# The attention stage of a small transformer on one core: score and projection products in three rounded terms

**Profiler page.** How to read it: one execution, slowest core, us unless ns; L and a number is a source line. 1 busy time by engine, 2 the same in 40 slices (tenths; PEclk the granted TensorE clock), 3 DMA queues, 4 the chain that set the end, 5 groups by cost and what they waited for, 6 DMA issues and landing times. The chain is left out here.

```text
span 869.3 us, 19958 instructions
## 1 busy us (share of the span) xinstructions
PE 782.9 (90%) x5634; PEld 576.2 (66%) x5634; DVE 580.9 (67%) x1454; ACT 468.8 (54%) x1096; POOL 220.9 (25%) x342
## 2 busy tenths in 40 slices
PE   6989545699999992999999999999979999999996
PEld 3769445578888881445454454454438999999996
DVE  1886677288888882355555555555555888888886
ACT  4871444266666661555555655555545555565553
POOL 3451744102222223411111111111121223232232
PEclk9999655599999996899999999999997999999999
DMA  9910233301211124222122222222110111111111
GB/s 178 204 20 2 56 91 88 87 21 42 47 46 46 45 49 95 64 60 78 54 68 68 54 72 64 54 72 63 46 32 11 31 34 27 36 27 36 27 27 36
DMA packets 109183, 49.14 MB, mean 57 GB/s; under 512 B 92855, under 2 KB 108299, under 8 KB 109148
## 3 DMA queue, kind: packets, MB, share of 16 engines
q1 hardware_dynamic: 108548, 48.61, 24.1%
q10 hardware_dynamic: 312, 0.08, 0.1%
q0 software_dynamic: 288, 0.02, 0.0%
HBM read 29.01 MB, written 13.37 MB: 49 GB/s over the span
## 5 line engine op out<-in xcount | busy, mean ns | idle before, releaser
L1372 ACT ACTIVATE attn<-at_scores 96x768 f32<-96x768 f32 x128 | 96.4, 802 | 38.1 <-PE at_scores L1296 38.1
L104 POOL TENSOR_TENSOR ln_variance<-ln_power,norm_consts 96x4 f32<-96x4 f32 x64 | 16.1, 252 | 370.8 <-DVE ln_power L98 370.8
L1410 DVE COPY xm<-at_xm 128x384 f32<-128x384 f32 x64 | 35.7, 557 | 105.9 <-PE at_xm L1282 105.9
L1296 PE MATMUL at_scores<-xm,x_scored 64*96 64x384 f32 x512 | 99.6, 508 | 3.4 <-issue 2.7
L1303 PE MATMUL at_ax<-attn,x_tokens 96*64 96x384 f32 x512 | 95.3, 493 | 0.0
L1414 DVE COPY attn_x<-at_ax 128x384 f32<-128x384 f32 x128 | 70.7, 555 | 34.6 <-PE at_ax L1303 31.2
L1130 DVE TENSOR_TENSOR gated<-hidden,ex_gate 128x384 f32<-128x384 f32 x128 | 68.8, 550 | 26.9 <-ACT hidden L1093 15.1
L1611 PE MATMUL la_y<-down_low,hidden_high 128*128 128x256 f32 (+1 forms) x384 | 83.2, 298 | 0.0
L1611 PE MATMUL la_y<-down_high,hidden_high 128*128 128x256 f32 (+1 forms) x384 | 78.3, 286 | 0.4 <-DVE chosen_output L1752 0.4
L1611 PE MATMUL la_y<-down_high,hidden_low 128*128 128x256 f32 (+1 forms) x384 | 77.9, 285 | 0.0
L1093 ACT ACTIVATE hidden<-ex_up,up_bias 128x384 f32<-128x384 f32 x128 | 69.1, 578 | 6.3 <-PE ex_up L1007 4.4
(11 more groups left out here) (187 smaller groups left out, 1731.0 us busy)
## 6 DMA issues: line engine op xcount, KB each, us to landing
x_projected<-xt_dram SPq DMA_DIRECT2D x64, 96.0 KB, 2.4
x_scored<-xt_dram SPq DMA_DIRECT2D x64, 96.0 KB, 2.4
image<-in_x SPq DMA_DIRECT2D x8, 441.0 KB
xs<-ln_high SPq DMA_DIRECT2D x32, 96.0 KB, 2.3
xs<-ln_low SPq DMA_DIRECT2D x32, 96.0 KB, 2.3
xn_dram<-ln_out SPq DMA_DIRECT2D x32, 96.0 KB, 1.7
xt_dram<-ln_turned SPq DMA_DIRECT2D x64, 48.0 KB, 2.0
x_tokens<-xn_dram SPq DMA_DIRECT2D x32, 96.0 KB, 2.1
```

What stands on the lines that cost most here:

```text
L1296: last = nc.tensor.matmul(ps_s[b % 2][0:T, bank(s)], x[q][side(s), b * T:(b + 1) * T], mv, start=True, stop=True)
L1372: nc.scalar.activation(attn[b][:, :].rearrange("p (s n) -> p s n", s=2), ps_s[b % 2][0:T, :].rearrange("p (s n) -> p s n", s=2)[:, :, 0:CH ...
L1410: nc.vector.tensor_copy(m[q][:, k * GT:(k + 1) * GT], ps_m[:, bank(0)]).then_inc(even_copied, 1)
```

**Timings so far.**

| What | Value |
|---|---|
| time, median of 3 runs | 874.47 us (874.22 to 876.54) |
| profiled execution: time, span | 871.14 us, 869.3 us |
| granted TensorE clock, mean of the span | 0.934 |
| attention, start of the first projection to start of the last sigmoid | 346.2 to 638.7 us |
| one pass, 523.6 to 532.7 us: busy PE, DVE, ACT, POOL | 9.09, 5.02, 5.23, 1.31 us of 9.10 |
| granted clock in that pass | 1.00 |
| one step of the normalisation on DVE or ACT (96x256) | 0.40 to 0.42 us |

**Task.**

```python
def _L1_attn_ref(q_input, Wq, Wk, Wv, Wo):
    q = (q_input.reshape(b * s, f) @ Wq).reshape(b, s, f, h)    # h = 8 heads, f = 64
    k = (q_input.reshape(b * s, f) @ Wk).reshape(b, s, f, h)
    v = (q_input.reshape(b * s, f) @ Wv).reshape(b, s, f, h)
    qkt = jnp.einsum('bifh,bjfh->bijh', q, k)
    attn = jax.nn.sigmoid(qkt * SCALE)
    wv = jnp.einsum('bijh,bjfh->bifh', attn, v)
    out = jax.nn.relu(wv.reshape(b * s, f * h) @ Wo)

h = _L0_tok_ref(x, L0_tok_W, L0_tok_b)
h = jnp.concatenate([h, txt], axis=1)
...
h = h + _L1_attn_ref(_layernorm(h, axis=-1), L1_attn_Wq, L1_attn_Wk, L1_attn_Wv, L1_attn_Wo)
h = h + _L1_ffn_ref(_layernorm(h, axis=-1), ...)
```

**Change tried.** The tokens, the score weights and the projected `xm` are each divided into a rounded high part and a rounded rest (type F32R). A product becomes three: high by high, low by high, high by low. They accumulate in the same bank, on the two halves of the partitions as before. Pool divides the tokens two groups ahead (and `score` once), ScalarE writes the high part of all four chunks of `xm`, and VectorE subtracts it from the bank for the low part. Before, each of ScalarE and VectorE copied two of the four chunks. The tokens come once, not twice, from memory, and the loops run in rings of four passes. Pool's preparation of weights for the last layer moves into its first passes.

```diff
+                nc.gpsimd.tensor_copy(P["score_high"][:, :], P["score"][:, :]).then_inc(score_split, 1)
+                pool.wait_ge(score_split, 1)
+                nc.gpsimd.tensor_tensor(P["score_low"][:, :], P["score"][:, :], P["score_high"][:, :].bitcast(F32),
+                                        ALU.subtract)
...
-        xp = [scratch(f"x_projected{i}", [128, GT]) for i in range(2)]
-        x = [scratch(f"x_scored{i}", [128, GT]) for i in range(2)]
+        x = [P[name][:, 0:GT] for name in ("wq_raw", "wk_raw")]
+        one = scratch("one", [128, 1])
+        xh, xl = ([scratch(f"x_{n}{i}", [128, GT], F32R) for i in range(RING)] for n in ("high", "low"))
         xt = [scratch(f"x_tokens{i}", [T, GB * D]) for i in range(2)]
-        m = [scratch(f"xm{i}", [128, CH * GT]) for i in range(2)]
+        mh, ml = ([scratch(f"xm_{n}{i}", [128, CH * GT], F32R) for i in range(2)] for n in ("high", "low"))
...
-        RUN = (-1, NG + 2, 5, NG - 2)
+        RUN = (-2, NG + 2, 6, NG - 3)
...
-                def body(g, q, edge):
-                    if within(edge, -1):
-                        if at_least(edge, -1, 2):
-                            sp.wait_ge(projected, g * 2)
+                def body(g, r, edge):
+                    q = r % 2
+                    if within(edge, -2):
+                        if at_least(edge, -2, 2):
+                            sp.wait_ge(x_low, g + 1)
                         for s in range(2):
-                            sp.dma_start(xp[1 - q][side(s), :], P["xt_dram"][:, bass.ds((g + 1) * GT, GT)]
-                                         ).then_inc(xp_loaded[1 - q], 16)
+                            sp.dma_start(x[q][side(s), :], P["xt_dram"][:, bass.ds((g + 2) * GT, GT)]
+                                         ).then_inc(x_loaded[q], 16)
                     if within(edge, 0):
                         if at_least(edge, 0, 2):
-                            sp.wait_ge(scored, (g - 1) * GB)
                             sp.wait_ge(applied, (g - 1) * GB)
-                        for s in range(2):
-                            sp.dma_start(x[q][side(s), :], P["xt_dram"][:, bass.ds(g * GT, GT)]
-                                         ).then_inc(x_loaded[q], 16)
                         sp.dma_start(xt[q][:, :], P["xn_dram"][:, bass.ds(g * GB * D, GB * D)]
-                                     ).then_inc(x_loaded[q], 16)
+                                     ).then_inc(tokens_loaded[q], 16)
                     if within(edge, 3):
                         sp.wait_ge(updated, g - 2)
                         sp.dma_start(P["h_dram"][bass.ds((g - 3) * GB, GB)].rearrange("b t d -> t b d"),
                                      h_at(g - 3)).then_inc(h_stored, 16)
-                run_bodies(sp, body, *RUN)
+                run_rings(sp, body, *RUN)
...
-                def project(g, q, p, edge):
+                def project(g, r, p, edge):
                     n = g * 2 + p
                     if p == 0:
-                        pe.wait_ge(xp_loaded[q], nth_of_parity(g, q) * 32)
+                        pe.wait_ge(x_low, g + 1)
                         if at_least(edge, 3, 0):
                             pe.wait_ge(updated, g - 2)
                     if edge is None or edge * 2 + p >= 1:
-                        pe.wait_ge(even_copied, n)
-                        pe.wait_ge(odd_copied, n)
-                    for s in range(2):
-                        k = 2 * p + s
-                        last = nc.tensor.matmul(ps_m[:, bank(s)], P["score"][side(s), k * 128:(k + 1) * 128],
-                                                xp[q][side(s), :], start=True, stop=True)
+                        pe.wait_ge(xm_low, n * 2)
+                    terms = ((P["score_high"], xh[r]), (P["score_low"], xh[r]), (P["score_high"], xl[r]))
+                    for i, (w, x) in enumerate(terms):
+                        for s in range(2):
+                            k = 2 * p + s
+                            last = nc.tensor.matmul(ps_m[:, bank(s)], w[side(s), k * 128:(k + 1) * 128], x[side(s), :],
+                                                    start=(i == 0), stop=(i == 2))
                     last.then_inc(projected, 1)
 
-                def scores(g, q, b, edge):
-                    n = g * GB + b
+                def scores(g, r, b, edge):
+                    n, q = g * GB + b, r % 2
                     if b == 0:
-                        pe.wait_ge(even_copied, (g + 1) * 2)
-                        pe.wait_ge(odd_copied, (g + 1) * 2)
-                        pe.wait_ge(x_loaded[q], nth_of_parity(g, q) * 48)
+                        pe.wait_ge(xm_low, (g + 1) * CH)
                     if edge is None or edge * GB + b >= 2:
                         pe.wait_ge(weighed, n - 1)
-                    for s in range(2):
-                        mv = m[q][side(s), :].rearrange("p (k b t) -> p k b t", k=CH, b=GB)[:, :, b, :]
-                        last = nc.tensor.matmul(ps_s[b % 2][0:T, bank(s)], x[q][side(s), b * T:(b + 1) * T], mv,
-                                                start=True, stop=True)
+                    for i, (x, m) in enumerate(((xh[r], mh[q]), (xh[r], ml[q]), (xl[r], mh[q]))):
+                        for s in range(2):
+                            mv = m[side(s), :].rearrange("p (k b t) -> p k b t", k=CH, b=GB)[:, :, b, :]
+                            last = nc.tensor.matmul(ps_s[b % 2][0:T, bank(s)], x[side(s), b * T:(b + 1) * T], mv,
+                                                    start=(i == 0), stop=(i == 2))
                     last.then_inc(scored, 1)
...
-                        done = (g + 2) * 2 if ahead else NG * 2
-                        pe.wait_ge(even_copied, done)
-                        pe.wait_ge(odd_copied, done)
+                        pe.wait_ge(xm_low, (g + 2) * CH if ahead else NG * CH)
...
-                def copy_odd(g, q, p, edge):
+                def round_projected(g, q, p, edge):
                     act.wait_ge(projected, g * 2 + (p + 1))
                     if p == 0 and at_least(edge, 0, 2):
                         act.wait_ge(scored, (g - 1) * GB)
-                    k = 2 * p + 1
-                    nc.scalar.activation(m[q][:, k * GT:(k + 1) * GT], ps_m[:, bank(1)], ACT.Copy
-                                         ).then_inc(odd_copied, 1)
+                    for s in range(2):
+                        k = 2 * p + s
+                        nc.scalar.activation(mh[q][:, k * GT:(k + 1) * GT], ps_m[:, bank(s)], ACT.Copy
+                                             ).then_inc(xm_high, 1)
...
-                def copy_even(g, q, p, edge):
-                    dve.wait_ge(projected, g * 2 + (p + 1))
+                def rest_projected(g, q, p, edge):
                     if p == 0 and at_least(edge, 0, 2):
                         dve.wait_ge(scored, (g - 1) * GB)
-                    k = 2 * p
-                    nc.vector.tensor_copy(m[q][:, k * GT:(k + 1) * GT], ps_m[:, bank(0)]).then_inc(even_copied, 1)
+                    for s in range(2):
+                        k = 2 * p + s
+                        dve.wait_ge(xm_high, g * CH + (k + 1))
+                        at = slice(k * GT, (k + 1) * GT)
+                        nc.vector.tensor_tensor(ml[q][:, at], ps_m[:, bank(s)], mh[q][:, at].bitcast(F32),
+                                                ALU.subtract).then_inc(xm_low, 1)
...
+                def split_x(g, r, edge):
+                    q = r % 2
+                    pool.wait_ge(x_loaded[q], nth_of_parity(g, q) * 32)
+                    if at_least(edge, 0, RING):
+                        pool.wait_ge(scored, (g - (RING - 1)) * GB)
+                    nc.gpsimd.tensor_tensor(xh[r][:, :], x[q][:, :], one[:, :].to_broadcast([128, GT]), ALU.mult
+                                            ).then_inc(x_high, 1)
+                    pool.wait_ge(x_high, g + 1)
+                    nc.gpsimd.tensor_tensor(xl[r][:, :], x[q][:, :], xh[r][:, :].bitcast(F32), ALU.subtract
+                                            ).then_inc(x_low, 1)
+
+                nc.gpsimd.memset(one[:, :], 1.0).then_inc(one_set, 1)
+                pool.wait_ge(one_set, 1)
...
+                def body(g, r, edge):
+                    if within(edge, -2):
+                        split_x(g + 2, (r + 2) % RING, None if edge is None else edge + 2)
                     if within(edge, 2):
-                        norm_rstd(nc, pool, L, P["norm_consts"], g - 2, q)
-                run_bodies(pool, body, *RUN)
+                        norm_rstd(nc, pool, L, P["norm_consts"], g - 2, r % 2)
+                    if edge == 0:
+                        pool.wait_ge(P["late_loaded"], 16 * len(late_loads(A, P)))
+                        both(P["up2_high"][:, :], P["up2_low"][:, :], P["up2_raw"][:, :], 1)
+                    if edge == 1:
+                        split_down(0)
+                    if edge == 2:
```

(92 more changed lines are left out.)

**Effect.** The kernel now needs 0.83% more time.

The kernel after takes 881.47 us (median of 5 runs, 880.08 to 882.54) against 874.22 us before in the same comparison. The ratio is 1.0083, with a 95% interval of 1.0058 to 1.0108. The profiled execution has a span of 878.3 us against 869.3 us, at a mean granted clock of 0.932 against 0.934.

The account below looks back on a forecast made before the run. TensorE bounded attention before; after, a 9.25 us loop through ScalarE and VectorE would, 0.15 us longer. Over 32 passes that adds 5 us, the start about 4, fewer turns give back 2: 881 us, range 862 to 903.

Parts of the forecast that it names:

- TensorE saves 1.0 us in a pass: Attention pass: six pairs of three rounded products save 0.165 us each, leaving TensorE alone about 8.1 us.
- The halves overlap on rounded operands: Score and projection matmuls: if both partition halves still overlap, three rounded terms cost about 0.52 us a pair.
- a clock that falls when TensorE waits: Attention: a doubt covered by the top of the range, 903 us; no size of its own.
- The loop takes 9.25 us: Attention pass, first scores round to the next: steps sum to 9.25 us, 0.15 us more than before.
- the fewer turns: Attention loops: fewer loop turns give back 2 us.
- Start: Start of attention: Pool's division ahead of the first projection and the first group's serial copies add about 4 us.
- The way to a faster kernel: Attention loop: steps overlap by another half microsecond, a pass takes 8.6 us, the kernel about 860 us; faster 0.27.

**Why the forecast held, and where its terms were off.**

The forecast was 881 us, slower by the length of a loop of hand-offs, and the measured time is 881.47 us against 874.22 before (ratio 1.0083, interval 1.0058 to 1.0108).

**Main cause.** The three rounded products do cost TensorE less than one float32 product, but they need a high part and a rest, and the rest can be made only after ScalarE has rounded. Before, the two engines copied side by side:

```profile
525.94 0.56 DVE L1410 COPY xm<-at_xm 128x384 f32<-128x384 f32 x1 [1.43 <-PE at_xm L1282]
526.03 0.49 ACT L1365 ACTIVATE xm<-at_xm 128x384 f32<-128x384 f32 x1
```

Now VectorE's subtraction is put behind ScalarE twice in a pass, each engine keeps its order, and the loop from one group's scores through two sigmoids, rounding, subtraction, centring, square, two more sigmoids, rounding, subtraction, and three further steps of VectorE back to the next scores takes 9.38 us. A pass before took 9.09 us, set by TensorE. With nothing taken out but the order changed, so that two of these VectorE steps run in the idle time ahead of the second subtraction, a pass took 8.73 us and the kernel 863.12 us. With the subtraction replaced by a copy that needs no rounded part first, a pass took 8.44 us with TensorE busy throughout, and the kernel 853.17 us. The amount of TensorE's work is not what sets the pass: with two of the three products left out the kernel took 882.37 us. At the full clock a pass fell by only 0.23 us, and in other passes a lower granted clock took that back.

**TensorE saves 1.0 us in a pass: right direction, too large.** The forecast took 0.165 us from each of six pairs (a pair is one product on each half of the partitions) and came to 8.1 us for TensorE alone. Two score pairs and a projection pair, from the first scores to the `apply` (sigmoid times tokens) behind them, took 2.11 us before (523.61 to 525.72 us) and 1.76 us after (519.93 to 521.69 us), so twice 0.35 = 0.7 us is saved in a pass. The two rows that end these stretches, before and after:

```profile
525.72 1.51 PE L1303 MATMUL at_ax<-attn,x_tokens 96*64 96x384 f32 x8
...
521.69 1.51 PE L1311 MATMUL at_ax<-attn,x_tokens 96*64 96x384 f32 x8
```

With the hand-off taken away, TensorE filled 8.44 us without a gap, 0.65 us below the 9.09 us of before. The step that was off is the start-to-start distance of 0.18 us used for every term: the first product of a run starts the second only 0.25 us later, and the next run of matmuls starts 0.27 us behind the last product. The forecast also had TensorE idle for over a microsecond of a pass; its profile shows 0.51 us, with 8.87 of 9.38 us busy. The same products filled 8.44 us when nothing held them up, so by that measure 0.94 us of the pass are not needed for work.

**The halves overlap on rounded operands: confirmed.** Two 64-row records, one on each half, start together, 0.17 to 0.19 us before the next two. Six records of one score pair of 384 columns start within 0.44 us, where one at a time at 0.18 us they would need 0.9 us. The Trainium skill's page "TensorEngine Tiling (Array Packing)", section "Key Properties", says that different tiles can load weights and multiply in parallel. The trace agrees. The other doubt of the forecast, a clock that falls when TensorE waits, did not come true in this kernel: its looped passes kept a granted clock of 1.00.

**The loop takes 9.25 us: measured 9.38.** The mis-sized term is the last copy before TensorE turns (transposes) the split tokens: put at 0.5 us, it measured 0.70 from its start to the turn's first matmul, 0.55 for the copy and 0.15 until TensorE started. The long middle was right: from the first rounding to the square was put at 1.9 us and took 1.90. Against the pass of 9.10 us the forecast thus said 0.15 us, and it is 0.29 us where no loop turn lies in the pass. With loop turns (0.30 us in every second pass before, 0.26 us in every fourth after) the means are 9.23 and 9.44 us. Over 27 passes, 0.29 us in each would be 7.8 us, and 5.8 us were measured: the fewer turns gave back the 2 us that were put down for them.

**Start: near the mark, and the total by compensation.** The first scores come 3.75 us later (354.58 against 350.83 us), where 4 us were put down. Of this, 2.44 us lie ahead of the first projection, which starts as Pool ends its division, and 1.3 us between it and the scores, where rounding and subtraction follow one another. But the next two passes, in which the normalisation for the next layer is not yet in the loop, are 0.8 us shorter than before, which the forecast left out; it also could not name 1.1 us more in the last layer. The terms of the profiled executions are the loop with +5.8 us over 27 passes, the start with +2.7 - 0.8 us and the end with +1.3 us. They add up to 9.0 us, where the medians differ by 7.25 us and the forecast had 7 us, so that 881 us was met to within 0.5 us is in part luck.

**The way to a faster kernel was a real one.** The forecast named steps that overlap by another half microsecond, a pass of 8.6 us and about 860 us. The change as made does not have that overlap; with two VectorE steps moved ahead of the second subtraction, at 8.73 us and 863.12 us, it does.

**Pool's division is not the price.** With Pool's division cut to 8 of 384 columns in the looped passes, passes stayed at 9.38 us and the kernel took 882.42 us, though Pool's work does slow one VectorE step beside it.

What stays open is the 1.1 us of the last layer, which varied by more than that (222.8 to 225.7 us) over kernels that left it alone. Rings of four passes and the tokens loaded once were not taken out one by one; both are also in the two faster kernels.

**What to carry to other kernels.**

When work is moved off a full engine in exchange for a dependent step on others, write down the whole round trip from that engine back to itself, in the order in which each engine issues, and compare it with the busy time that is left: here 9.38 us of round trip hid 0.65 us of saved work. In such a loop, look for steps that stand behind a long wait and don't need it; moving two of them ahead of the wait gave 18 us (881.47 to 863.12 us) without taking any work away. When a value is split into high and rest on two engines, look at where the rounding stands in its engine's order, as the rest waits for it: here VectorE stood still for 1.5 and 1.63 us in front of it.

**What the runs showed of the hardware.**

A VectorE step with two operands from on-chip memory (scaling, 96x256) took 0.82 to 0.92 us in 23 looped passes where it ran beside Pool's 128x384 product of 0.82 us, and 0.42 us in nearly all looped passes where Pool's product was cut to 8 columns. In each of the 23 passes Pool's product had started first, and the step ended 0.27 to 0.29 us after the product did. VectorE's subtractions out of TensorE's banks were not slowed in this way: in the kernel with two VectorE steps moved ahead, a pair of them ran beside Pool's product and took 1.02 us, as in the passes without it. The Trainium skill's page "SBUF — State Buffer", section "SBUF: two separate sides", describes an exclusive lock of a port pair between GpSimd and VectorE operations with two such inputs, with the loser blocked for the other's whole instruction. The trace agrees: the step that started at 520.09 us ended at 520.92 us, after Pool's product ended at 520.64 us.

Taking work from TensorE went with a lower clock here. With two of three products left out, TensorE stood still for up to 2 us of a pass (busy 7.13 of 9.16 us), and the granted clock over 40 us stretches of attention was 0.85 to 0.96 instead of 1.00, as parts of some passes ran at 1.2 GHz and not at 2.4 GHz. A pass at a mean of 0.84 took 9.91 us, and the 16 matmuls of the value product, 1.52 us at full clock, took 2.71 us in it. The kernel after, with TensorE idle for 0.51 us of a pass, kept 1.00. That the idle time lowered the clock is argued from these two kernels and not shown by a run that changes idle time alone.
